# Turning half of y by VectorE block transposes and a trip through DRAM instead of by TensorE

## The diff under test

In batches 0 to 6, y of row pairs 0 and 1 is no longer turned by TensorE. VectorE turns it in 32x32 blocks (new turn N) into the place where the normalised x of the same pair stood, SyncE writes it to DRAM (Y) and fetches it back with the blocks in place (J), ScalarE rounds the high half (J) and GpSimd subtracts for the low half (J). Pairs 2 and 3, and all of the last batch, are turned by TensorE as before. The turns of every engine are in a new order. The old setup turn J is now called C, and the third burst of warming matmuls has 17 instead of 21.

```diff
-    PE_ORDER = """S0 S1 Y1' G2' S2 G3' S3 O6' O7' S4 S5 F0' V0 Y2' F1' Y3' S6 O0 V1 V2 S7 O1 F2' V3 F3' Y0 O2 O3 O4 G0 G1
-        O5"""
-    ACT_ORDER = """G1' N0' O5' P6' E0 Y1' E1 P7' G2' E2 N1' G3' E3 O6' H0 O7' N2' H1 E4 N3' H2 E5 F0' P0 V0 Y2' H3 Y3' P1
-        W0 P2 P3 O0 V1 V2 E6 F1' D0 O1 E7 P4 V3 P5 Y0 F2' X0 X1 O2 O3 F3' O4 X2 G0 X3"""
-    DVE_ORDER = """M0 L0 R5' M1 Q0 K0 Y1' M2 Q1 L1 M3 K1 G2' Q2 L2 G3' Q3 R6' B0 K2 R7' M4 B1 Q4 M5 F0' L3 K3 Q5 B2 Y2' V0
-        B3 F1' Y3' Z0' M6 V1 R0 V2 Q6 M7 Z1' F2' R1 Q7 V3 F3' Y0 X0 X1 Z2' R2 R3 X2 G0 G1 R4 X3 Z3'"""
-    POOL_ORDER = """N0' C5' P6' P7' L0 C6' L1 C7' N1' L2 L3 P0 N2' U0' C0 P1 P2 N3' U1' C1 P3 P4 U2' C2 C3 P5 U3' C4"""
-    SP_ORDER = """P0 P1 A3' Q0 Q1 P2 Q2 P3 A0 Q3 A1 Z0' Z1' A2 Z2' Z3'"""
+    PE_ORDER = """S0 S1 S2 S3 G2' G3' O6' O7' S4 Y2' S5 F0' S6 V0 V1 F1' Y3' S7 F2' F3' O0 O1 V2 V3 O2 O3 O4 G0 G1 O5"""
+    ACT_ORDER = """G0' X2' G1' O4' N0' N1' X3' O5' E0 P6' E1 P7' E2 G2' G3' E3 J0' N2' O6' O7' H0 J1' Y2' E4 N3' H1 E5 H2
+        P0 H3 V0 W0 V1 P1 F0' E6 P2 P3 Y3' F1' D0 E7 O0 O1 P4 V2 P5 V3 X0 X1 O2 O3 F2' F3'"""
+    DVE_ORDER = """M0 R4' M1 X2' X3' M2 N1' R5' Q0 Q1 M3 G2' Q2 L0 Q3 G3' K0 L1 L2 K1 R6' K2 R7' M4 B0 Y2' Q4 M5 L3 K3 Q5
+        B1 B2 B3 F0' M6 V0 F1' V1 Q6 Y3' M7 F2' Z0' F3' Q7 R0 V2 R1 N0 V3 X0 X1 Z1' R2 R3 Z2' G0 Z3' G1"""
+    POOL_ORDER = """C4' N0' C5' P6' P7' J0' L0 C6' C7' L1 J1' L2 L3 N1' N2' P0 U0' P1 P2 P3 N3' U1' C0 C1 P4 P5 C2 C3 U2'
+        U3'"""
+    SP_ORDER = """Y1' A1' A2' P0 J1' P1 A3' Q0 Q1 P2 Q2 P3 Z0' Y0 Q3 J0 Z1' Z2' A0 Z3'"""
...
-    WARM = (22, 11, 21)
+    WARM = (22, 11, 17)
...
+        def y_slot(p):
+
+            return xn[:, 2 * p:2 * p + 2, :].rearrange("p t d -> p (t d)")
...
+                    elif kind == "Y":
+
+                        sp.wait_ge(y_turned, y_turns[(n, b.known)])
+                        sp.dma_start(y_kept[n].rearrange("p q r -> p (q r)"), y_slot(n)).then_inc(y_written[n], 16)
+                    elif kind == "J":
+                        sp.wait_ge(y_written[n], y_trips(b, n))
+                        fetch(y_slot(n), y_kept[n].rearrange("(i a) q r -> q a i r", i=QUADS), y_loaded[n])
...
+                    elif kind == "J":
+
+                        pool.wait_ge(y_raw_hi_ready, y_rounded[(n, b.known)])
+                        nc.gpsimd.tensor_tensor(y_half(yT_lo, b, n), y_quads(n), y_half(yT_hi, b, n).bitcast(f32),
+                                                ALU.subtract).then_inc(y_lo_ready, 1)
...
+                if (p, b.known - 2) in y_reduced:
+                    act.wait_ge(y_lo_ready, y_reduced[(p, b.known - 2)])
...
+                    elif kind == "J":
+
+                        act.wait_ge(y_loaded[n], QUADS * y_trips(b, n))
+                        if b.known * NP + n >= YS:
+                            before = divmod(b.known * NP + n - YS, NP)
+                            used = Job(Batch(before[0], 0), "F", before[1])
+                            act.wait_ge(bank_full[used.bank], used.used + 1)
+                        nc.scalar.activation(y_half(yT_hi, b, n), y_quads(n), ACT.Identity).then_inc(y_raw_hi_ready, 1)
...
+                    elif kind == "N":
+                        for t in range(t0, t1):
+                            added = Job(b, "O", t)
+                            dve.wait_ge(bank_drained[added.bank], added.used + 1)
+                        dve.wait_ge(x_turned, b.count(NP, n + 1))
+                        turned = y_slot(n).rearrange("p (q k t s) -> p t k q s", q=QUADS, k=KC, t=2)
+                        for t in range(t0, t1):
+                            last = nc.vector.transpose(turned[:, t % 2], y[:, t, :].rearrange("p (k q a) -> p k q a", k=KC, q=QUADS))
+                        last.then_inc(y_turned, 1)
...
-                        take_bank(job, Job(b, "Y", n))
+                        if (n, b.known) in y_turns:
+                            take_bank(job)
+                            pe.wait_ge(y_lo_ready, y_reduced[(n, b.known)])
+                        else:
+                            take_bank(job, Job(b, "Y", n))
```

More of the change, by code:

```diff
@@ L61, in sandwich_block_kernel @@
     YS = 3
[L73 to L79, removed]
@@ L80, in sandwich_block_kernel @@
-    POOL_FIRST = """L0' L1' L2' L3' L0 L1 L2 L3 P0 P1 C0 P2 P3 C1 C2 C3 P4 P5 C4"""
-    SP_FIRST = """I0 A0' A1' A2' A3' P0 P1 Q0 Q1 P2 Q2 P3 A0 Q3 A1 A2"""
-    PE_ORDER = """S0 S1 Y1' G2' S2 G3' S3 O6' O7' S4 S5 F0' V0 Y2' F1' Y3' S6 O0 V1 V2 S7 O1 F2' V3 F3' Y0 O2 O3 O4 G0 G1
-        O5"""
-    ACT_ORDER = """G1' N0' O5' P6' E0 Y1' E1 P7' G2' E2 N1' G3' E3 O6' H0 O7' N2' H1 E4 N3' H2 E5 F0' P0 V0 Y2' H3 Y3' P1
-        W0 P2 P3 O0 V1 V2 E6 F1' D0 O1 E7 P4 V3 P5 Y0 F2' X0 X1 O2 O3 F3' O4 X2 G0 X3"""
@@ L86, in sandwich_block_kernel @@
-    DVE_ORDER = """M0 L0 R5' M1 Q0 K0 Y1' M2 Q1 L1 M3 K1 G2' Q2 L2 G3' Q3 R6' B0 K2 R7' M4 B1 Q4 M5 F0' L3 K3 Q5 B2 Y2' V0
-        B3 F1' Y3' Z0' M6 V1 R0 V2 Q6 M7 Z1' F2' R1 Q7 V3 F3' Y0 X0 X1 Z2' R2 R3 X2 G0 G1 R4 X3 Z3'"""
-    POOL_ORDER = """N0' C5' P6' P7' L0 C6' L1 C7' N1' L2 L3 P0 N2' U0' C0 P1 P2 N3' U1' C1 P3 P4 U2' C2 C3 P5 U3' C4"""
-    SP_ORDER = """P0 P1 A3' Q0 Q1 P2 Q2 P3 A0 Q3 A1 Z0' Z1' A2 Z2' Z3'"""
-    PE_LAST = """S0 S1 Y1' F0' G2' F1' S2 O6' T0 G3' S3 Y2' T1 O7' S4 T2 V0 S5 O0 T3 O1 Y3' S6 V1 S7 Y0 V2 F2' O2 O3 F3'
-        V3 O4 T6 O5 F0 T7 Y1 O6 Y2 O7 F1 F2 Y3 Y4 F3 F4"""
@@ L92, in sandwich_block_kernel @@
[L92 to L98, removed]
@@ L99, in sandwich_block_kernel @@
-    SP_LAST = """P2 Z0' Q2 Z1' Z2' Z3' Z0 Z1 Z2 Z3 Z4"""
-    WARM = (22, 11, 21)
+    PE_FIRST = """I0 C0 I1 C1 A0 X0' X1' C2 I2 G0' G1' X2' S0 S1 A1 X3' S2 S3 G2' G3' I4 V0 S4 S5 V1 S6 O0 S7 O1 V2 O2 V3
+        O3 G0 G1 O4 O5"""
+    ACT_FIRST = """C0 I0 H0' H1' A0 X0' X1' I1 H2' I2 G0' G1' X2' H3' I3 C1 X3' E0 E1 A1 H0 E2 I4 G2' G3' E3 H1 H2 H3 V0 W0
+        I5 P0 E4 E5 V1 P1 O0 D0 P2 E6 O1 E7 V2 O2 P3 V3 X0 X1 O3 P4 P5"""
+    DVE_FIRST = """L0' K0' I0 L1' K1' C1 I1 L2' K2' L3' A0 X0' X1' C2 I2 K3' C3 G0' G1' X2' L0 M0 L1 M1 K0 L2 L3 K1 X3' M2
+        Q0 I3 A1 K2 Q1 Q2 B0 M3 G2' K3 G3' I4 Q3 B1 B2 B3 M4 M5 Q4 Q5 V0 V1 M6 M7 R0 Q6 Q7 R1 V2 N0 X0
+        X1 V3 R2 R3 G0 I5 G1"""
@@ new lines, in sandwich_block_kernel @@
+    POOL_FIRST = """L0' L1' L2' L3' L0 L1 L2 L3 P0 P1 P2 C0 C1 C2 P3 C3 P4 P5"""
+    SP_FIRST = """I0 A0' A1' A2' A3' P0 Q0 P1 Q1 P2 Q2 P3 Y0 Q3 J0 A0"""
+    PE_ORDER = """S0 S1 S2 S3 G2' G3' O6' O7' S4 Y2' S5 F0' S6 V0 V1 F1' Y3' S7 F2' F3' O0 O1 V2 V3 O2 O3 O4 G0 G1 O5"""
[3 more added lines that the diff above has]
+        B1 B2 B3 F0' M6 V0 F1' V1 Q6 Y3' M7 F2' Z0' F3' Q7 R0 V2 R1 N0 V3 X0 X1 Z1' R2 R3 Z2' G0 Z3' G1"""
@@ new lines, in sandwich_block_kernel @@
+    POOL_ORDER = """C4' N0' C5' P6' P7' J0' L0 C6' C7' L1 J1' L2 L3 N1' N2' P0 U0' P1 P2 P3 N3' U1' C0 C1 P4 P5 C2 C3 U2'
+        U3'"""
+    SP_ORDER = """Y1' A1' A2' P0 J1' P1 A3' Q0 Q1 P2 Q2 P3 Z0' Y0 Q3 J0 Z1' Z2' A0 Z3'"""
+    PE_LAST = """S0 S1 S2 T0 G2' S3 G3' O6' T1 T2 Y2' S4 O7' F0' S5 V0 T3 S6 F1' O0 S7 O1 V1 Y3' V2 F2' F3' O2 O3 Y0 V3
+        O4 T6 O5 F0 T7 O6 Y1 Y2 O7 F1 Y3 F2 Y4 F3 F4"""
+    ACT_LAST = """G0' X2' G1' O4' X3' O5' E0 P6' P7' G2' T0 E1 E2 G3' O6' E3 J0' T1 N0' Y2' E4 T2 N1' N2' O7' F0' J1' N3'
+        E5 T3 V0 O0 F1' O1 V1 Y3' N0 V2 E6 P4 F2' P5 O2 F3' Y0 O3 E7 V3 O4 T6 O5 T7 F0 O6 Y1 N1 N2 N3 Y2
+        O7 Y3 F1 Y4 N4 F2 F3 F4"""
@@ L103, in sandwich_block_kernel @@
+    DVE_LAST = """X2' M0 R4' X3' R5' M1 M2 T0 G2' M3 N1' G3' R6' T1 M4 Y2' T2 Q4 F0' R7' M5 Q5 V0 T3 F1' M6 Z0' M7 R0 R1
+        V1 Y3' F2' V2 F3' Z1' R2 Y0 R3 V3 Z2' R4 Z3' T6 R5 F0 T7 Z0 R6 Y1 Y2 F1 R7 Y3 F2 Y4 Z1 F3 F4 Z2
+        Z3 Z4"""
+    POOL_LAST = """C4' C5' P6' P7' C6' J0' N0' N1' C7' J1' U0' N2' C0 U1' C1 N3' P4 C2 P5 C3 U2' U3' C4 C5 N0 U0 C6 N1 N2
+        N3 C7 U1 N4 U2 U3 U4"""
+    SP_LAST = """Y1' J1' P2 Q2 Z0' Z1' Z2' Z3' Z0 Z1 Z2 Z3 Z4"""
+    WARM = (22, 11, 17)
     AHEAD = {"W": 1, "R": 1, "A": 2}
@@ L200, in sandwich_block_kernel @@
     turned_by_pe = counts_of(in_act, "T")
+    y_turns, y_rounded = counts_of(in_dve, "N"), counts_of(in_act, "J")
+    y_reduced, y_rounded_by_pe = counts_of(in_pool, "J"), counts_of(in_act, "Y")
     def t_count(b, n, g):
@@ L209, in sandwich_block_kernel @@
     x_kept = nc.dram_tensor("x_kept", (PART, QUADS, RUN), f32, kind="Internal").ap()
+    y_kept = nc.dram_tensor("y_kept", (NP, PART, QUADS, KC * 2 * QUAD), f32, kind="Internal").ap()
     p_kept = [nc.dram_tensor(f"p_kept{p}", (PART, QUADS, (4 * p + 3) * QUAD), f32, kind="Internal").ap()
@@ L322, in sandwich_block_kernel @@
         y_hi_ready = sem("y_hi_ready")
+        y_turned = sem("y_turned")
+        y_written = [sem(f"y_written{p}") for p in range(NP)]
+        y_loaded = [sem(f"y_loaded{p}") for p in range(NP)]
+        y_raw_hi_ready = sem("y_raw_hi_ready")
+        y_lo_ready = sem("y_lo_ready")
         scores_ready = sem("scores_ready")
@@ L387, in split_block, with y_quads, y_half, y_trips @@
```

(18 more changed lines are left out.)

## The program it belongs to

```python
def attn(x, Wq, Wk, Wv, Wo):                 # per batch, causal, D = 256
    q, k, v = x @ Wq, x @ Wk, x @ Wv
    scores = where(causal_mask, -big, q @ k.T)
    return softmax(scores * 256 ** -0.5) @ v @ Wo

def ffn(x, W, b, logits, u):                 # one of 8 operators is drawn
    idx = argmax(log_softmax(logits) + gumbel(u))
    return x @ W[idx] + b[idx]

x = x + layernorm(attn(layernorm(x), Wq, Wk, Wv, Wo))     # x: (8, 1024, 256) float32
x = x + layernorm(ffn(layernorm(x), W, b, logits, u))
```

## Where the time went without the edit

| | us |
|---|---|
| time, median of 3 | 386.6 (386.1 to 387.54) |
| profiled execution, its own time | 387.12 |
| its span | 385.3 |
| TensorE busy | 373.7 (97%) |
| VectorE busy | 309.2 (80%) |
| ScalarE busy | 286.0 (74%) |
| GpSimd busy | 223.3 (58%) |
| DMA moved | 67.89 MB |
| TensorE's share of the chain that ended last | 88% |

### Profiler output for the unedited kernel

One profiled execution on the slowest core, in us unless ns is written; L12 is line 12 of the kernel. 1 busy time (PEld: TensorE's weight loads), 2 busy tenths in 40 slices (PEclk: granted clock), 3 DMA queues, 4 the chain that ended last, 5 costly groups with the idle time before them and its releaser, 6 DMA issues.

```text
span 385.3 us, 7859 instructions
## 1 busy us (share of the span) xinstructions
PE 373.7 (97%) x2639; PEld 352.8 (92%) x2639; DVE 309.2 (80%) x714; ACT 286.0 (74%) x768; POOL 223.3 (58%) x398
## 2 busy tenths in 40 slices
PE   7999899999999999999999999999999999999993
PEld 6889799999899989999899989999999998999992
DVE  4798757898979988798979988899887988557566
ACT  5996766968768686877779688677878687575753
POOL 5241467456873667465785568546774657413825
PEclk9999989999999999999999999999999999999998
DMA  6427962498926986479845988269854877006012
GB/s 218 151 84 252 267 165 80 150 252 216 257 88 211 230 239 190 133 233 253 208 151 171 236 239 237 88 218 235 216 176 143 266 213 208 3 0 206 28 56 82
DMA packets 44892, 67.89 MB, mean 176 GB/s; under 512 B 7604, under 2 KB 37556, under 8 KB 43956
## 3 DMA queue, kind: packets, MB, share of 16 engines
q1 hardware_dynamic: 39536, 52.44, 46.1%
q10 hardware_dynamic: 5316, 14.94, 15.7%
HBM read 34.41 MB, written 32.96 MB: 175 GB/s over the span
## 4 chain that ended last, share of the span: by engine, by line
PE 88%; DMA 4%; ACT 3%; DVE 1%; issue 1%; POOL 1%; ACTq 0%; POOLq 0%; DVEq 0%
PE bank L1037 58%; PE score L1037 24%; PE bank L1185 3%; DMA x_turn<-x_kept 3%; PE score L1139 1%; DMA p_turn<-in_L_attn_Wq_dram 1%; PE bank L1156 1%; DVE xT_lo L975 1%; ACT f_junk L794 1%; ACT xn L627 1%; ACTq L769 0%; PE bank L1092 0%; ACT probs L723 0%; POOL f_rstd L516 0%; DVE xT_lo L821 0%
## 5 line engine op out<-in xcount | busy, mean ns | idle before, releaser
L562 POOL TENSOR_TENSOR pT_lo<-p_turn,pT_hi 128x640 fp32r<-128x640 f32 (+7 forms) x58 | 83.0, 1442 | 15.7 <-ACT pT_hi L730 15.7
L1037 PE MATMUL bank<-v_hi,pT_lo 128*128 128x258 f32 x288 | 82.8, 287 | 0.2
L1037 PE MATMUL bank<-v_lo,pT_hi 128*128 128x258 f32 x288 | 81.1, 282 | 0.0
L1037 PE MATMUL bank<-v_hi,pT_hi 128*128 128x258 f32 x288 | 81.1, 282 | 0.0
L516 POOL TENSOR_TENSOR o_rstd<-o_ss,minus_half 128x1 f32<-128x1 f32 x64 | 39.7, 623 | 64.6 <-ACT o_junk L777 64.5
L1037 PE MATMUL score<-xT_hi,g_lo 128*128 128x384 f32 (+4 forms) x176 | 62.4, 354 | 0.0
L1037 PE MATMUL score<-xT_hi,g_hi 128*128 128x384 f32 (+4 forms) x176 | 61.0, 347 | 0.0
L1037 PE MATMUL score<-xT_lo,g_hi 128*128 128x384 f32 (+4 forms) x176 | 61.0, 346 | 0.0
L942 DVE CUSTOM_DVE_ANT_0 neg_scores<-score,mask 128x128 f32<-128x128 f32 (+3 forms) x64 | 47.9, 749 | 13.0 <-PE score L1037 11.6
L1037 PEld LDWEIGHTS bank<-v_hi,pT_lo 128*128 128x128 f32 x288 | 54.5, 189 | 3.1 <-issue 2.3
L1037 PEld LDWEIGHTS bank<-v_lo,pT_hi 128*128 128x128 f32 x288 | 54.5, 189 | 0.7
(11 more groups left out here) (117 smaller groups left out, 1038.2 us busy)
## 6 DMA issues: line engine op xcount, KB each, us to landing
x_sb<-in_L_attn_x_dram SPq DMA_DIRECT2D x32, 256.0 KB, 4.5
out_dram<-f_sb SPq DMA_DIRECT2D x31, 256.0 KB, 3.5
x_kept<-x_turn ACTq DMA_DIRECT2D x7, 1024.0 KB, 5.3
x_turn<-x_kept ACTq DMA_DIRECT2D x28, 256.0 KB, 5.5
p_kept<-p_turn SPq DMA_DIRECT2D x7, 960.0 KB, 5.3
p_turn<-p_kept SPq DMA_DIRECT2D x28, 240.0 KB, 4.4
p_kept<-p_turn SPq DMA_DIRECT2D x8, 704.0 KB, 3.1
p_turn<-p_kept SPq DMA_DIRECT2D x32, 176.0 KB, 6.0
```

Of the source, the lines that this page charges most:

```text
L562: nc.gpsimd.tensor_tensor(p_half(pT_lo, b, n), p_quads(n), p_half(pT_hi, b, n).bitcast(f32), ALU.subtract).then_inc(p_lo_ready, 1)
L1037: last = nc.tensor.matmul(dst, l, r, start=(i == 0), stop=(i == len(passes) - 1))
```

## Timing with the edit

The kernel now needs 1.6% less time.

| | before | after |
|---|---|---|
| time, median | 387.07 us (4 runs) | 380.91 us (380.09 to 381.4, 4 runs) |
| profiled execution, its own time | 387.12 us | 380.77 us |
| its span | 385.3 us | 379.0 us |

The ratio is 0.9844, with a 95% interval of 0.9817 to 0.9872: faster by 6.2 us, or 1.6%.

What follows compares the result with a forecast made beforehand. TensorE was taken as the limit; most of the 6.2 us of removed transposes, less about 1.5 us for new waits, gave 386.6 - 4.7 = 381.9 us, range 378.8 to 387.0 us.

Steps and rivals of the forecast that it cites:

- a PSUM bank given back for each group: Seven of eight batches: each removed group of four y transposes also gives a PSUM bank back; no time put on it.
- That TensorE is the limit, so its work comes off the time: From 180 to 225 us TensorE was busy 45.00 of 45.00 us, so removed work should shorten the time without new waits.
- 0.44 us a group, 6.2 us for 14: Two of four y transpose groups go in seven batches: 0.44 us of the last-ending chain each, 6.2 us for 14.
- The costs on VectorE, GpSimd and in the DMA queues: Per batch 0.3 us more VectorE and 2.6 us more GpSimd; DMA share rising from 0.74 to some 0.82.
- none of them lies on TensorE's path if the product with the FFN weights stands late enough: New work stays off TensorE's path with that product after six score groups and two O groups, which looked late enough.
- About 1.5 us for new waits where transfers queue behind each other: Deduction from the 6.2 us gain: about 1.5 us lost to new waits where transfers queue behind each other.
- The forecast's way to the other side: Small packets delay p and x, TensorE waits 1 us a batch or more, reordered turns add waits; 8 us gives 388.5 us.

## Looking back

### Why the prediction was right, and where a term was off

The prediction was 381.9 us, a gain of 4.7 us; the change measured 380.91 us against 387.07 us, a gain of 6.2 us (5.8 us against the 386.75 us of 21 runs of the kernel before). That it came this close is in part luck: the transposes were priced 0.9 us too high, and the rest, put at a loss of 1.5 us, came out as a gain of about 0.6 us.

**The main cause**: 14 groups of four TensorE transposes left an engine that had no free time. With the four transposes put back for each of the 14 pairs, and all of the new work and order kept, the kernel took 386.17 us, 5.3 us more than the changed kernel, and a middle batch took 44.22 us instead of 43.34 us, twice the 0.44 us that a group has in the chain of waits. With the new order alone and every pair turned by TensorE, the kernel took 386.96 us, which is the time of the kernel before. The forecast also counted a PSUM bank given back for each group. The put-back transposes wrote into the bank of the product behind them and took none of their own, so the 5.3 us are TensorE time alone and the banks can share in no more than the 0.6 us left.

**That TensorE is the limit, so its work comes off the time: right.** It was busy for 45.00 of 45.00 us in the middle before and after, and there 1.14 us a batch were won.

**0.44 us a group, 6.2 us for 14: right in size in the middle, too much outside it.** The five middle batches give 0.88 us each. Outside of them the put-back groups cost only about 1 us where four of them stand for 1.8 us, so all 14 are worth 5.3 us.

**The costs on VectorE, GpSimd and in the DMA queues, and that none of them lies on TensorE's path if the product with the FFN weights stands late enough: right in the middle batches.** The two block transposes took 2 x 0.423 us (0.417 forecast), GpSimd's subtraction 1.302 us (1.29 forecast), the DMA share is 0.82 as forecast. TensorE has no wait at all from 91.5 to 330 us.

**About 1.5 us for new waits where transfers queue behind each other: the term that was off.** No such wait shows. With 14 more copies of 256 KB in the same small pieces on the same queue the kernel took 380.6 us against 380.91 us without them. New waits did come, but in the first 60 us and from the new order: TensorE's idle time there went from 4.8 to 8.0 us. The two largest new ones, 1.1 us each for the first low halves of g and p, end at 18.0 and 45.8 us, before the first y is sent to DRAM at 46.2 us, and the kernel with the new order and no trips of y has them too. They ate the 1.3 us of the three groups that were removed there, and in the two profiles that were compared also an advantage in the clock: the kernel before ran 3.4 us at 1.2 GHz near 48 us, the changed one did not. Over the 21 executions of the kernel before, the 8 with a mean granted clock of 0.995 or less took 387.25 to 388.44 us and the others 386.13 to 386.89 us. So the clock goes with about 1.3 us of its time; that the slower ones had the same stretch as the profile is inferred. Against the median of the 13 faster ones, 386.54 us, the gain is 5.6 us.

The forecast's way to the other side, 8 us of waits, adds up to 388.4 us by its own terms and not to 388.5 us; nothing hangs on it.

**What the prediction didn't have: the new order wins in the middle.** Of the 1.14 us a batch the transposes explain 0.88 us; the other 0.26 us were short stalls of the old order around the G products, where the low half of x came late. Products that started over 0.1 us late add up to 1.3 us in the five middle batches before and to none after, nor with the transposes put back. This also is why it paid to redo the order: with three quarters of the same transposes left out of the old order (42 of 56, and none of the new work), the kernel took 384.57 us, 2.2 us less where 4.6 us of TensorE time were gone (42 times 0.11 us), and the late starts there grew to 3.4 us. TensorE ran ahead of VectorE and waited for x. That the new order alone is worth nothing, the removal in the old order about half of itself, and both together 5.8 us was measured. That the order's own gain in the middle (about 1.3 us) and its loss before batch 2 cancel is read from the profiles, and no run took the two apart.

The Trainium skill, "VectorE: DVE Perf Modes", section "The three transpose paths", says that VectorE turns only 32x32 blocks. The kernel bears this out: its block turn needs the trip through DRAM to put the blocks in place, 2.8 us out and 3.6 us back by the medians of single issues. The Trainium skill, "VectorE: DVE Perf Modes", section "Rules for kernel authors", advises TensorE for a 128x128 transpose whose result may go to PSUM. The measurement decides otherwise for this kernel, 380.91 us against 386.96 us with every pair turned by TensorE in the new order: TensorE had no free time there, and the others had.

The Trainium skill, "TensorE: Matmul & The Clock Gate", section "Part 4: PE-mode transpose", gives about 275 ns for a 128x128 transpose of bf16 inside a kernel. The records of the float32 ones here are as long (median 272 ns), but that is one record's own length: they start 0.11 us apart, and four in a row take 0.44 us of the chain. The sum has to go by the latter.

### What to carry to other kernels

Work that leaves an engine without idle time comes off the time at its rate in the chain, not at its record's length: here 0.44 us for four overlapping transposes of 272 ns. Redo the order of the turns with it, since the engine that got faster arrives earlier at everything it waits for; leaving out three quarters of these transposes in the old order gave only about half of their worth. A longer way round on engines with free time (here 16 us of GpSimd in 45, and DMA at 0.74) cost nothing measurable where its result is asked for only after six score groups and two O groups of the next batch; how much earlier it could be asked for, no run tested. One run that adds to the suspected traffic settles more cheaply than an argument whether traffic is the cost.

### What the runs showed of the hardware

- DMA traffic at a share of 0.85 and 238 GB/s from 91.5 to 330 us, a part of it in 512-byte pieces, did not slow the kernel by the median of five runs (380.6 us against 380.91 us at 0.81 and 226 GB/s). The Trainium skill, "DMA: Bandwidth & Descriptors", section "Specifications", gives 512 B as the smallest transfer at line rate. These pieces are just that size, and 56 more issues of 64 KB landed in 2.7 us each by the median; no run here has smaller ones to compare.
- In its profiled execution the kernel before idled 1.9 us on TensorE until 46.6 us and ran at the lower clock level for 3.4 us from 47.6 us on. With the new order alone TensorE idled 2.4 us until 51.0 us, and the level was low for 3.4 us from 50.7 us on. The other four profiles idle 2.0 to 2.1 us at the same place and stay at 2.4 GHz. The 21 executions of the kernel before, whose mean granted clock ranges from 0.991 to 1.0, fall into two groups about 1.3 us apart, so the same program seems to have such a stretch in some executions and not in others.
